# Where GpSimd issues its gathers among the additions and scatters of an edge tile

## The chip, the cores and the metric

One Trainium2 chip, one core of it. The metric is the device time of one execution in microseconds, the median of three runs. The inputs, the weights and the result lie in DRAM; the program is one launch.

## The reference

The reference is one message-passing layer of an equivariant graph network with a residual and a layer norm. There are 50000 nodes of 160 values (64 scalars and 32 vectors of three components) and, in this case, 25000 edges with four attributes. Cut to what matters:

```python
xj0, xj1 = _split(node_features[col])
m0, m1 = _tp(xj0, xj1, e0, e1, wm000, wm011, wm101, wm110)
d0, d1 = _lin(xj0, xj1, lm0, lm1)
msgs = _merge(m0 + d0, m1 + d1)
agg = jax.ops.segment_sum(msgs, row, num_segments=N)
a0, a1 = _split(agg)
x0, x1 = _split(node_features)
u0, u1 = _tp(x0, x1, a0, a1, wu000, wu011, wu101, wu110)
ud0, ud1 = _lin(x0, x1, lu0, lu1)
return node_features + _merge(u0 + ud0, u1 + ud1)
...
x = _layernorm(x + _L0_gnn_ref(x, edge_index, ...), axis=-1)
```

The products with `wu...` are linear in the aggregate `a`, so the kernel applies them to each edge's message and adds the result up per node: an edge needs the features of its source node and of its target node, and its result is added to a row of a DRAM table.

## The kernel before, in words

The edges are cut into 49 tiles of 512 (128 partitions by J = 4). For each tile all engines run a function `body(t, ...)`, the same tile on all of them up to a fixed lead: in the body t the products of tile t are computed, the inputs of tile t + 1 are turned into matmul operands (the front), the gathers of tile t + 2 are issued, and the results of tile t - 1 are scattered (the back). The bodies 0 to 2 and the last two are written out; those between run in a hardware loop with two bodies each. After the tiles a second stage adds the node's own part and normalizes the 50000 rows; it loads the accumulated table `acc`.

What each engine does in a body:

- VectorE (L770 to L812) multiplies matmul results in PSUM by operands in SBUF, in a fixed order: for each of four steps m, `vectors(3m)`, `scalars(2m)`, `vectors(3m+1)`, `both_t(2m)`, `vectors(3m+2)`, `scalars(2m+1)`, `both_t(2m+1)`. `vectors` is L790, `scalars` L776, `both_t` L799.
- GpSimd (L481 to L522) takes part of these products (`share`, L458) and adds the three components of `vectors`' result up: `add_components(t, m)`, two instructions L468 and L470, called four times in a body. The text calls them the first to the fourth additions (m = 0 to 3). They wait for `vectors(3m+2)` through `p_made`. It also splits the gathered target features in two subtractions (`rest_x`, L418 and L422, with a copy by ScalarE, L602, ahead of each), makes the edge features (L435 to L439), multiplies a mask (`mark_prior`, L477), and issues the indirect DMAs.
- An indirect gather comes as a pair: `gather(j)` for j = 0 to 3, L404 and L406, fetches one row per partition for the source node into G and one for the target node into XI. The text calls them pair 0 to 3. ScalarE's split (L602), with which the front of a body begins, waits for all four pairs of XI.
- An indirect scatter `scatter(b, j)`, j = 0 to 3, L449, adds 128 rows of UL into `acc` in DRAM. Each waits until the one before has landed (L447, semaphore `scattered`), since two of them may add to the same row. The text calls them scatter 0 to 3.
- TensorE (L988 to L1029) fills the banks for VectorE (`fill_p` L879, `fill_z` L886) and sums its products: `contract_a` L901, `sums` L923 and L929, `contract_b` L910. It runs in the order in which the code stands. `sums(u, s)` of an odd s = 2m + 1 waits at L920 for the additions m, and `fill_p(3m+5)`, for which VectorE waits, stands behind it.
- ScalarE evacuates small results from PSUM, SyncE copies rows of source features into the arena (`copy_x0`, L300) as soon as `a_used` says that TensorE is done with the buffer, and replicates operands (L266).

The order on GpSimd is written out by hand. All waits of a call stand at its start, so GpSimd's in-order queue holds everything behind a call that waits. The DMAs that GpSimd issues (gathers and scatters) go through one software queue, q0; SyncE's go through q1, ScalarE's few through q10.

`gather_start(t + 2)` copies the tile's indices into `icur` and waits once for everything that the gathers overwrite; `gather(j)` itself has no wait.

Of the kernel before, what the change touches and what calls it, by code (L numbers as in the profile page):

```python
# [108 lines left out]
def body_pos(t, back, front):  # L109
    order = [a for a in ORDER if (back and a in BACK) or (front and a in FRONT)]  # L110
    return Pos(NFRONT if isinstance(t, int) and t == 0 else t * NAUX + (2 * NFRONT - NAUX), order)
# [6 lines left out]
def build(nc, x, xT, xQ, idx, srcT, attr, wm, w000, w110, wt, wl, c_sel, c_eyeb, c_eye, c_fold, c_place, c_sum,  # L118
# [4 lines left out]
    with ctx:  # L123
# [261 lines left out]
        def _(pool):  # L385
            pool.wait_ge(tables_in, 32)

            def gather_start(f, pos=None):
                if pos:
                    pool.wait_ge(xi_in, f * 64)  # L390
                    pool.wait_ge(xj_in, f * 64)
                pool.tensor_copy(icur[:, :], idx_all[:, bass.ds(f * (2 * J), 2 * J)]).then_inc(idx_cur, 1)
                pool.wait_ge(idx_cur, f + 1)
                if pos:

                    pool.wait_ge(feat_pool, f * 3)
                    pool.wait_ge(feat_copy, f * 2)
                    pool.wait_ge(hx_done, f)
                    pool.wait_ge(rx_done, f)
                    pool.wait_ge(aux_evac, pos.after("xt"))  # L400
                pool.sem_inc(parted, 1)

            def gather(j):
                pool.indirect_dma_start(G[:, j, :], None, x,  # L404
                                        bass.IndirectOffsetOnAxis(ap=icur[:, j:j + 1], axis=0)).then_inc(xj_in, 16)
                pool.indirect_dma_start(XI[:, j, FRONT_PAD:FRONT_PAD + C], None, x,  # L406
                                        bass.IndirectOffsetOnAxis(ap=icur[:, J + j:J + j + 1], axis=0)).then_inc(xi_in, 16)
# [7 lines left out]
            def rest_x(f, step):  # L415
                if step == 0:
                    pool.wait_ge(hx_done, f + 1)
                    pool.tensor_tensor(by_group(R[:, :, :]), by_group(XI[:, :, FRONT_PAD + F0:FRONT_PAD + C]), split(SX, 0),  # L418
                                       ALU.subtract).then_inc(rx_done, 1)
                else:  # L420
                    pool.wait_ge(mx_done, f + 1)
                    pool.tensor_tensor(split(SX, 2), by_group(R[:, :, :]), split(SX, 1), ALU.subtract  # L422
                                       ).then_inc(lx_done, 1)

            def features(f, pos=None):
                pool.wait_ge(xj_in, f * 64 + 64)
                pool.wait_ge(attr_cur, f + 1)
                if pos:

                    pool.wait_ge(aux_evac, pos.after("xt"))  # L430
                a4 = acur[:, :, :].rearrange("p j (a u) -> p j a u", u=1)
                xj0 = G[:, :, 0:F0].rearrange("p j (a u) -> p j a u", a=1)
                xj1 = G[:, :, F0:C].rearrange("p j (k u) -> p j k u", k=3)
                by_a = F[:, :, 0:512].rearrange("p j (a u) -> p j a u", a=4)
                pool.tensor_tensor(by_a[:, :, :, 0:F0], xj0.to_broadcast((P, J, 4, F0)),  # L435
                                   a4.to_broadcast((P, J, 4, F0)), ALU.mult).then_inc(feat_pool, 1)
                pool.tensor_tensor(by_a[:, :, 0:3, F0:F0 + F1], xj1, a4[:, :, 3:4, :].to_broadcast((P, J, 3, F1)),
                                   ALU.mult).then_inc(feat_pool, 1)
                pool.tensor_tensor(F[:, :, 512:KF].rearrange("p j (k u) -> p j k u", k=3), xj1,  # L439
                                   a4[:, :, 0:3, :].to_broadcast((P, J, 3, F1)), ALU.mult).then_inc(feat_pool, 1)  # L440

            def scatter(b, j, pos, first=False):
                pool.wait_ge(aux_evac, pos.after(f"ud{j // 2}"))
                pool.wait_ge(sidx_made, b + 1)
                pool.wait_ge(acc_zeroed, 16 * NT)
                if not (first and j == 0):
                    pool.wait_ge(scattered, b * 64 + 16 * j)  # L447
                pool.sem_inc(parted, 1)
                pool.indirect_dma_start(acc, bass.IndirectOffsetOnAxis(ap=sidx[:, j:j + 1], axis=0), UL[:, j, :], None,  # L449
                                        compute_op=ALU.add).then_inc(scattered, 16)  # L450

            def share(t, s, par):

                pool.wait_ge(pa_in[s % 4], pa_landed(t, s))
                if s == SHARED[0]:
                    pool.wait_ge(aux_evac, a0_after(t))
                half = PA[:, s % 4, 2:4, :]
                pool.tensor_tensor(half, RX[:, par, 0:1, :].to_broadcast((128, 2, T)), half, ALU.mult).then_inc(ps_made, 1)  # L458

            def add_components(t, m, fresh):  # L460

                g = 6 * (m % 2)
                q = QB[:, m % 2, :, :]
                part = PB[:, g:g + 6, :].rearrange("p (i k) e -> p i k e", k=3)
                pool.wait_ge(p_made, t * NP + (3 * m + 3))
                if not (fresh and m < 2):
                    pool.wait_ge(q_used, t * S + (2 * m - 2))
                pool.tensor_tensor(q, part[:, :, 0, :], part[:, :, 1, :], ALU.add).then_inc(q_half, 1)  # L468
                pool.wait_ge(q_half, t * (S // 2) + (m + 1))
                pool.tensor_tensor(q, q, part[:, :, 2, :], ALU.add).then_inc(q_made, 1)  # L470

            def mark_prior(b):

                pool.wait_ge(same_made, b + 1)
                if not (isinstance(b, int) and b == 0):
                    pool.wait_ge(dup_made, b)
                pool.tensor_tensor(prior[:, :, :], same[:, :, :],  # L477
                                   earlier[:, :].rearrange("p (a e) -> p a e", a=1).to_broadcast((P, J, P)),
                                   ALU.mult).then_inc(prior_made, 1)

            def body(t, par, back, front):  # L481
                pos = body_pos(t, back, front)
                first = isinstance(t, int) and t == 1
                f, b, fresh = t + 1, t - 1, not back
                gathers = front and not (isinstance(t, int) and t + 2 >= TILES)
                scatters = back and not first
                if front:
                    rest_x(f, 0)
                    rest_x(f, 1)
                share(t, 1, par)  # L490
                share(t, 2, par)
                add_components(t, 0, fresh)
                if front:
                    features(f, pos)
                if scatters:
                    scatter(b, 0, pos)
                share(t, 3, par)
                if gathers:
                    gather_start(t + 2, pos)
                    gather(0)  # L500
                add_components(t, 1, fresh)
                if scatters:
                    scatter(b, 1, pos)
                if gathers:
                    gather(1)
                share(t, 5, par)
                if gathers:
                    gather(2)
                add_components(t, 2, fresh)
                if scatters:  # L510
                    scatter(b, 2, pos)
                if gathers:
                    gather(3)
                mark_prior(t)
                if first:
                    scatter(b, 0, pos, first)
                add_components(t, 3, fresh)
                if first:
                    for j in range(1, J):
                        scatter(b, j, pos)  # L520
                elif scatters:
                    scatter(b, 3, pos)  # L522
# [8 lines left out]
            for j in range(J):  # L531
                gather(j)
            pool.wait_ge(consts_in, NCONST)
            body(0, 0, False, True)
            body(1, 1, True, True)
            body(2, 0, True, True)
            with pool.Fori(0, (TILES - 5) // 2) as i:
                body(2 * i + 3, 1, True, True)
# [604 lines left out]
```

## Time and profile before

| | |
|---|---|
| median of 3 runs | 3215.41 us (3214.12 to 3225.42) |
| the profiled execution | 3207.29 us |
| its span in the profile | 3205.5 us |
| busy: TensorE, VectorE | 2836.3 us, 2831.7 us (88% each) |
| busy: GpSimd, ScalarE | 2484.7 us (78%), 1118.9 us (35%) |
| DMA: moved, mean rate | 668.76 MB, 209 GB/s |

The profile is of one execution on the one core. A busy share says how long instructions of an engine ran, not whether the engine set the pace. The chain of waits follows the end of the program back, at each step to what released it. In a timeline a row is start, duration, engine, line, operation, and in brackets how long the engine stood idle before it and what ended that. The durations of GpSimd's indirect DMAs are the time in which it makes the descriptors, not the transfer; the transfer ends when its semaphore is raised.

### The profile page before, as it was taken

What the parts mean: (1) busy time and instruction counts of PE and PEld (TensorE: products, weight loads), DVE (VectorE), ACT (ScalarE), POOL (GpSimd) and SP (SyncE); (2) the same over time, 40 slices, a digit from 0 to 9 for tenths busy, and PEclk for the clock granted to TensorE, in tenths of its full rate; (3) what the DMA queues carried; (4) which work ended last, traced back from release to release, by engine and by line L of the source; (5) the groups of instructions that cost most, each with busy time, mean ns of one, the idle gap of its engine ahead of it and who ended that gap; (6) DMA issues with size and microseconds to landing.
All of it is one profiled execution on the core that took longest, in us unless ns stands there. A gap on an engine that the chain in (4) does not pass through costs nothing.

```text
span 3205.5 us, 56292 instructions
## 1 busy us (share of the span) xinstructions
PE 2836.3 (88%) x19845; PEld 1064.4 (33%) x19845; DVE 2831.7 (88%) x2310; ACT 1118.9 (35%) x2757; POOL 2484.7 (78%) x1866
## 2 busy tenths in 40 slices
PE   4859999999999999999999999999999999995664
PEld 1213333333333333333333333333333333333554
DVE  3849999999998999999899999999989999994777
ACT  2313333333333333333333333323333333322667
POOL 5648888888888888888888888888888888873222
PEclk9979999999999999999999999999999999997887
DMA  9978889889898898888888889888888888986997
GB/s 299 326 204 190 194 179 200 194 182 200 185 195 186 190 201 189 195 190 192 191 183 194 190 193 199 189 186 195 188 196 183 192 192 181 202 188 242 382 337 252
DMA packets 191153, 668.76 MB, mean 209 GB/s; under 512 B 32896, under 2 KB 96384, under 8 KB 140800
## 3 DMA queue, kind: packets, MB, share of 16 engines
q1 hardware_dynamic: 136720, 586.66, 76.2%
q0 software_dynamic: 47040, 48.21, 8.5%
q10 hardware_dynamic: 7344, 33.30, 2.6%
q8 instruction: 23, 0.38, 0.0%
q14 instruction: 26, 0.21, 0.0%
HBM read 523.53 MB, written 86.70 MB: 190 GB/s over the span
## 4 chain that ended last, share of the span: by engine, by line
issue 27%; POOL 25%; PE 24%; DMA 17%; DVE 4%; ACT 2%; SPq 1%; POOLq 1%; ACTq 0%; DVEq 0%
DMA acc<-UL,sidx 8%; DMA front<-x_dram,icur 7%; POOL arena L468 7%; PE banks L901 6%; PE banks L923 5%; PE banks L886 4%; POOL front L406 4%; POOL front L404 4%; DVE arena L799 3%; POOL acc L449 2%; PE banks L982 2%; PE banks L985 2%; POOL arena L458 2%; ACT ST L613 1%; PE banks L879 1%
## 5 line engine op out<-in xcount | busy, mean ns | idle before, releaser
L799 DVE TENSOR_TENSOR arena<-banks,RX 128x3072 f32<-128x3072 f32 x392 | 1312.6, 3348 | 14.5 <-DMA RX<-RX 14.5
L790 DVE TENSOR_TENSOR arena<-banks,RX 128x1024 f32<-128x1024 f32 x588 | 716.8, 1219 | 253.0 <-PE banks L879 193.3
L923 PE MATMUL banks<-arena,sum 128*32 128x512 f32 x4704 | 759.9, 604 | 32.4 <-POOL arena L470 32.0
L901 PE MATMUL banks<-arena,weights 128*32 128x512 f32 x6272 | 759.8, 602 | 0.0
L776 DVE TENSOR_TENSOR arena<-banks,arena 128x2048 f32<-128x2048 f32 (+1 forms) x392 | 685.8, 1749 | 10.3 <-DMA arena<-xs 5.8
L929 PE MATMUL banks<-arena,weights 128*32 128x512 f32 x1176 | 554.8, 594 | 0.0
L458 POOL TENSOR_TENSOR arena<-RX,arena 128x1024 f32<-128x1024 f32 x196 | 491.3, 2517 | 19.6 <-DMA arena<-xs 18.9
L468 POOL TENSOR_TENSOR arena<-arena 128x1024 f32<-128x1024 f32 x196 | 467.9, 2387 | 24.3 <-DVE arena L790 22.5
L470 POOL TENSOR_TENSOR arena<-arena 128x1024 f32<-128x1024 f32 x196 | 464.7, 2371 | 15.4
L449 POOL DMA_INDIRECT acc<-UL,sidx x196 | 316.7, 1616 | 195.4 <-DMA acc<-UL,sidx 128.4
L886 PE MATMUL banks<-RX,weights 64*128 64x512 f32 x784 | 444.7, 648 | 22.2 <-DVE arena L799 21.7
L887 PE MATMUL banks<-XT,weights 64*128 64x512 f32 x784 | 444.8, 648 | 0.0
L923 PEld LDWEIGHTS banks<-arena,sum 128*32 128x32 f32 x4704 | 189.6, 111 | 511.1 <-issue 509.9
L613 ACT ACTIVATE front<-banks 128x512 f32<-128x512 f32 (+1 forms) x245 | 145.8, 596 | 566.0 <-PE banks L967 564.2
L901 PEld LDWEIGHTS banks<-arena,weights 128*32 128x32 f32 x6272 | 164.5, 109 | 345.2 <-issue 338.0
L404 POOL DMA_INDIRECT front<-x_dram,icur x196 | 194.4, 992 | 93.5 <-issue 49.3
L879 PE MATMUL banks<-ST,sel 32*128 32x512 bf16 x1176 | 230.1, 388 | 21.2 <-DVE arena L790 19.7
L619 ACT ACTIVATE RX<-banks 32x512 f32<-32x512 f32 x294 | 173.0, 589 | 204.5 <-PE banks L971 110.1
L406 POOL DMA_INDIRECT front<-x_dram,icur x196 | 188.6, 962 | 59.8 <-issue 59.8
L613 ACT ACTIVATE UL<-banks 128x320 f32<-128x320 f32 x196 | 85.8, 438 | 372.0 <-DMA acc<-UL,sidx 137.4
L967 PE MATMUL banks<-eye,front 128*128 128x128 f32 (+1 forms) x980 | 161.6, 289 | 26.1 <-ACT RX L619 24.1
L750 ACT ACTIVATE arena<-arena 128x160 f32<-128x160 f32 x392 | 166.6, 507 | 22.1 <-POOL arena L562 21.3
(92 smaller groups left out, 3041.8 us busy)
## 6 DMA issues: line engine op xcount, KB each, us to landing
arena<-xs SPq DMA_DIRECT2D x784, 512.0 KB, 6.4
RX<-RX SPq DMA_DIRECT2D x288, 192.0 KB, 8.1
acc<-zeros SPq DMA_DIRECT2D x49, 640.0 KB, 11.3
arena<-acc SPq DMA_DIRECT2D x49, 640.0 KB, 6.6
out_dram<-arena ACTq DMA_DIRECT2D x49, 640.0 KB, 6.6
rows<-srcT_dram SPq DMA_DIRECT2D x49, 256.0 KB, 7.2
arena<-xT_dram SPq DMA_DIRECT2D x18, 512.0 KB, 6.7
front<-xT_dram SPq DMA_DIRECT2D x15, 512.0 KB, 7.8
```

The costliest lines, as they stand in the source:

```text
L449: pool.indirect_dma_start(acc, bass.IndirectOffsetOnAxis(ap=sidx[:, j:j + 1], axis=0), UL[:, j, :], None, compute_op=ALU.add).then_inc(sca ...
L458: pool.tensor_tensor(half, RX[:, par, 0:1, :].to_broadcast((128, 2, T)), half, ALU.mult).then_inc(ps_made, 1)
L468: pool.tensor_tensor(q, part[:, :, 0, :], part[:, :, 1, :], ALU.add).then_inc(q_half, 1)
L470: pool.tensor_tensor(q, q, part[:, :, 2, :], ALU.add).then_inc(q_made, 1)
L776: dve.tensor_tensor(PA[:, b, 0:n, :], a0_bank[:, :, 0:T].to_broadcast((128, n, T)), PA[:, b, 0:n, :], ALU.mult).then_inc(pa_made, 1)
L790: dve.tensor_tensor(out, p_banks[:, :, 0:T], by, ALU.mult).then_inc(p_made, 1)
L799: dve.tensor_tensor(ZZ[:, h, :, :].rearrange("p (n k) e -> p n k e", n=2), z_banks[:, :, 0:T].rearrange("p n (k e) -> p n k e", k=1) .to_b ...
L886: pe.matmul(z_banks[:, 0, 0:T], WT[0:64, s, :], RX[0:64, par, 0, :], start=True, stop=True)
L887: pe.matmul(z_banks[:, 1, 0:T], WT[64:128, s, :], XT[64:128, par, :], start=True, stop=True).then_inc(z_filled, 1)
L901: last = pe.matmul(acc0[32 * q:32 * q + 32, 0:T], W000[:, 4 * s + i, o:o + 32], PA[:, s % 4, i, :], start=(s == 0 and half == 0), stop=False)
L923: last = pe.matmul(acc1[32 * k:32 * k + 32, 0:T], sum4[:, 28 - 4 * s:60 - 4 * s], ZZ[:, s % 2, 3 * n + k, :], start=(s == 0 and n == 0), s ...
L929: last = pe.matmul((acc1, acc0)[n][96:128, 0:T], W110[:, c, 32 * n:32 * n + 32], QB[:, (c // 2) % 2, c % 2, :], start=(c == 0 and n == 0), ...
```

## The change

GpSimd's order of calls in a body is changed. Before, pair 0 stands in front of the second additions, pair 1 behind them and scatter 1, pair 2 in front of the third additions, pair 3 behind them and scatter 2. After, pairs 0 and 1 stand in front of the second additions, pair 2 behind them and scatter 1, pair 3 in front of the third additions, and none behind scatter 2. All calls stay, none is altered.

```diff
                 if gathers:
                     gather_start(t + 2, pos)
                     gather(0)
+                    gather(1)
                 add_components(t, 1, fresh)
                 if scatters:
                     scatter(b, 1, pos)
                 if gathers:
-                    gather(1)
+                    gather(2)
                 share(t, 5, par)
                 if gathers:
-                    gather(2)
+                    gather(3)
                 add_components(t, 2, fresh)
                 if scatters:
                     scatter(b, 2, pos)
-                if gathers:
-                    gather(3)
                 mark_prior(t)
```

## Rows read from the trace of the kernel before

**Rows 1.** The page: busy times, and the chain that ended last by engine and line.

```profile
PE 2836.3 (88%) x19845; PEld 1064.4 (33%) x19845; DVE 2831.7 (88%) x2310; ACT 1118.9 (35%) x2757; POOL 2484.7 (78%) x1866
...
issue 27%; POOL 25%; PE 24%; DMA 17%; DVE 4%; ACT 2%; SPq 1%; POOLq 1%; ACTq 0%; DVEq 0%
DMA acc<-UL,sidx 8%; DMA front<-x_dram,icur 7%; POOL arena L468 7%; PE banks L901 6%; PE banks L923 5%; PE banks L886 4%; POOL front L406 4%; POOL front L404 4%; DVE arena L799 3%; POOL acc L449 2%; PE banks L982 2%; PE banks L985 2%; POOL arena L458 2%; ACT ST L613 1%; PE banks L879 1%
```

**Rows 2.** GpSimd's timeline: scatter 2 of the bodies 2 and 46.

```profile
260.16 1.63 POOL L449 DMA_INDIRECT acc<-UL,sidx  x1 [0.16 <-issue]
...
2784.36 1.63 POOL L449 DMA_INDIRECT acc<-UL,sidx  x1
```

**Rows 3.** GpSimd's lines, 260 to 2784.3 us: busy, mean ns; idle, releasers.

```profile
L449 POOL DMA_INDIRECT acc<-UL,sidx x176 | 285.0, 1619 | 120.4 <-DMA acc<-UL,sidx 94.9 <-issue 18.1 <-ACT RX L613 1.3
...
L418 POOL TENSOR_TENSOR front<-front,SX 128x384 f32<-128x384 f32 x44 | 52.5, 1194 | 28.8 <-ACT SX L602 28.8
L422 POOL TENSOR_TENSOR SX<-front,SX 128x384 bf16<-128x384 f32 x44 | 40.3, 915 | 46.7 <-ACT SX L602 46.7
```

**Rows 4.** GpSimd's timeline, an undisturbed body, from scatter 3 to the next.

```profile
1361.85 1.62 POOL L449 DMA_INDIRECT acc<-UL,sidx  x1 [2.44 <-DMA acc<-UL,sidx]
...
1365.06 0.92 POOL L422 TENSOR_TENSOR SX<-front,SX 128x384 bf16<-128x384 f32 x1 [0.63 <-ACT SX L602]
...
1405.59 1.63 POOL L449 DMA_INDIRECT acc<-UL,sidx  x1 [0.15 <-issue]
...
1409.77 1.30 POOL L477 TENSOR_TENSOR prior<-same,earlier 128x512 f32<-128x512 f32 x1
1411.02 2.39 POOL L468 TENSOR_TENSOR arena<-arena 128x1024 f32<-128x1024 f32 x1
1413.49 2.36 POOL L470 TENSOR_TENSOR arena<-arena 128x1024 f32<-128x1024 f32 x1
1418.88 1.62 POOL L449 DMA_INDIRECT acc<-UL,sidx  x1 [3.03 <-DMA acc<-UL,sidx]
```

**Rows 5.** The chain in order of time, around two bodies' ends.

```profile
1405.59 12.46 DMA acc<-UL,sidx
...
1580.08 13.06 DMA front<-x_dram,icur
```

**Rows 6.** GpSimd's timeline, a body with late gathers, to its scatter 2.

```profile
1576.86 1.63 POOL L449 DMA_INDIRECT acc<-UL,sidx  x1
...
1590.54 1.62 POOL L449 DMA_INDIRECT acc<-UL,sidx  x1 [3.42 <-DMA acc<-UL,sidx]
1593.78 0.90 POOL L418 TENSOR_TENSOR front<-front,SX 128x384 f32<-128x384 f32 x1 [1.62 <-ACT SX L602]
1596.10 0.91 POOL L422 TENSOR_TENSOR SX<-front,SX 128x384 bf16<-128x384 f32 x1 [1.42 <-ACT SX L602]
...
1636.60 1.63 POOL L449 DMA_INDIRECT acc<-UL,sidx  x1 [0.17 <-issue]
```

**Rows 7.** TensorE's timeline: the sums behind the second and the third additions.

```profile
1505.11 0.63 PE L923 MATMUL banks<-arena,sum 128*32 128x512 f32 x3 [0.33 <-POOL arena L470]
...
1519.11 0.63 PE L923 MATMUL banks<-arena,sum 128*32 128x512 f32 x3 [0.63 <-POOL arena L470]
```

**Rows 8.** VectorE's timeline: vectors(8) and vectors(11) of the same body.

```profile
1507.98 1.23 DVE L790 TENSOR_TENSOR arena<-banks,RX 128x1024 f32<-128x1024 f32 x1 [0.68 <-PE banks L879]
...
1521.97 1.23 DVE L790 TENSOR_TENSOR arena<-banks,RX 128x1024 f32<-128x1024 f32 x1 [0.64 <-PE banks L879]
```

**Rows 9.** Stretch of 44 periods: PE, PEld, DVE, ACT, POOL busy; clock; DMA; GB/s.

```profile
260.16:2784.36 2524.20, 2388.96 (x16949) 818.14 (x16941) 2357.58 (x1234) 834.83 (x2068) 2171.88 (x1364) 0.99 0.87 191
```

**Rows 10.** Packets of GpSimd's queue, 1425.5 to 1428.5, then 2841 to 2844 us.

```profile
q0 software_dynamic: 144, 0.08, 21.2%
...
q0 software_dynamic: 144, 0.08, 20.7%
```

**Rows 11.** GpSimd's timeline: scatter 2 of the body 47, which has no gathers.

```profile
2835.25 1.59 POOL L449 DMA_INDIRECT acc<-UL,sidx  x1 [0.16 <-issue]
```

**Rows 12.** A stretch right behind a late gather, columns as in rows 9.

```profile
1591.00:1600.00 9.00, 6.73 (x35) 2.24 (x35) 4.51 (x4) 4.38 (x14) 5.97 (x5) 0.81 1.02 224
```

## The prediction

> **What bounds the kernel now.** I read the busy shares and the chain of waits first [rows 1]. No engine is full: TensorE and VectorE are busy 88%, GpSimd 78%. Yet GpSimd and DMA together hold 42% of the chain, and the two largest DMA entries are the scatter into acc and the gather into front, both of GpSimd's queue. So I went to GpSimd's timeline. A body is one tile of 512 edges; I number its scatters 0 to 3. Scatter 2 starts at 260.16 in the body t = 2 and at 2784.36 in t = 46 [rows 2]: 44 periods in 2524.2 us, 57.37 us each. This is what the sum is made against.
>
> In a period GpSimd stands still at few places only [rows 3]: before its scatters (120.4 us over 44 bodies, 94.9 of it for the scatter before to land) and before the two subtractions of rest_x (28.8 and 46.7 us). An undisturbed body shows the loop [rows 4]: scatter 3 starts at 1361.85, all that follows runs without a gap worth naming (the second subtraction waits 0.63 us), and scatter 2 starts at 1405.59, **43.74 us** later. From there to scatter 3 it is 13.29 us, of which work (scatter, pair of gathers 3, mark_prior, the two fourth additions, up to 1415.85) is 10.26; the rest is a wait for scatter 2 to land. The chain names it: 12.46 us from scatter 2's start to its landing, and 0.8 until scatter 3 starts [rows 5].
>
> In other bodies the loop has a second closing point: pair 3, issued last at 1580.08, lands 13.06 us later [rows 5]; ScalarE's split and rest_x wait for it. There rest_x waits 1.62 and 1.42 us, and scatter 3 to scatter 2 takes 46.06 us (1590.54 to 1636.60) in place of 43.74 [rows 6].
>
> So the period is 43.74 for GpSimd's row of work, plus late gathers, plus scatter 2 to scatter 3. The late gathers cost 28.8/44 = 0.65 and 46.7/44 - 0.63 = 0.43, together **1.08 us** a body [rows 3, 4]. What is left of 57.37 is **12.55**; the other way, 10.26 + 94.9/44 = 12.4. I take 12.5.
>
> **The change, part by part.** Nothing is added or removed; a pair is two indirect gathers. GpSimd issues the same 8 gathers, 4 scatters and additions per body, in another order. Only its own DMA queue is reordered; SyncE and ScalarE issue theirs from the same places.
>
> *Pair 3 from behind scatter 2 to in front of the third additions.* It now leaves where pair 2 left. The third additions (4.8 us, as the fourth from 1411.02 to 1415.85 [rows 4]), scatter 2 (1.63) and its own 2.55 no longer lie between, so it leaves some 9 us earlier against scatter 2 and should have landed before ScalarE asks. This returns the 1.08 us a body, and no more: rest_x's 0.63 us is the round trip through ScalarE and stays. What is late next is scatter 2.
>
> *One more pair between scatter 3 and scatter 2.* Every pair is now ahead of scatter 2. A pair costs, from the end of scatter 2 (1405.59 + 1.63) to mark_prior at 1409.77, **2.55 us** [rows 4]. The 43.74 becomes 46.29. Behind scatter 2 the work shrinks by the same 2.55, but scatter 3 waits there for the landing, so the time given back only lengthens that wait.
>
> *Second and third additions 2.55 us later (pair 1 stands in front of both).* TensorE's sums wait for them already, 0.33 us after the second and 0.63 after the third [rows 7], and VectorE then waits 0.68 for TensorE [rows 8]. So TensorE, VectorE and, through a_used, SyncE's copies are tied to these additions and slip with them: the traffic around scatter 2 keeps its place relative to it. The wait in front of the second sums grows to about 2.9 us. I cost it at nothing: VectorE is busy 2357.58/44 = 53.6 us a period [rows 9], its stalls would come to 2.55 + 0.68 + 0.64 = 3.9, and 57.5 is below the new period. If that cover is gone, the excess over 58.8 is the price. The fourth additions, no longer behind pair 3, would wait about 1 us for VectorE; scatter 3 waits longer anyway, so nothing.
>
> *Scatters 0 and 1, share 5, mark_prior* keep their durations. Scatter 1 comes 2.55 us later, scatter 2 keeps its distance to it and never waited for it: nothing.
>
> **The unknown: how fast scatter 2 lands** with no gather behind it. Upper end: 13.68 us from scatter 2 to scatter 3, at 1576.86 and 1590.54 [rows 6]. Lower end: scatter 3 has no gather behind it; issued at 1418.88 [rows 4], its 144 packets are over by 1428.5 [rows 10], 9.6 us, with 0.8 makes 10.4. Lower still, in the body t = 47, which has no gathers at all, scatter 2 starts at 2835.25 [rows 11] and its 144 packets are over by 2844 [rows 10], 8.75, with 0.8 makes 9.55. I keep 12.5: scatter 2 with all copies in their places is the nearest row, while scatter 3 and body 47 meet SyncE's copies at another point.
>
> The Trainium skill (DMA: Bandwidth & Descriptors, section on queues, rings and completion order) says that an engine takes descriptors of a ring in order and that the semaphore's write lands only after every earlier write of that engine, across its queues; by it a gather queued behind does not hold a scatter back, and 12.5 stands. By the row of scatter 3 it would be 10.4 and the kernel about 25 us faster. No row before settles it; this is the main rival below.
>
> **Sum.** 43.74 + 2.55 + 12.5 = 58.79 us a period, 1.42 more than 57.37. Times 44 is 62.5, and 2.55 once, for the first scatter 2: **+65 us**. The profiled execution took 3207.3 and would take 3272; the median of the runs is 8 us above it, so I forecast **3280**.
>
> **Rivals.** *Scatter 2 lands sooner (faster).* The point of decision is 57.37 - 46.29 = 11.1 us from scatter 2 to scatter 3. At 10.4 the period is 56.7: 44 x -0.68 + 2.55 = -27, 3188. At 9.55 it is 55.8: -66, 3150. For it: the two scatters without gathers behind them [rows 10, 11]. Against: in those the copies run at other points. Chance 0.17.
>
> *It cancels (no change).* The landing shrinks by about 1.4 us, what the pair costs less what late gathers gave: 3215, within 3199 to 3231 (0.5%, about what a measurement of this kernel can tell from no change). For it: half of the gap between the two kinds of rows. Chance 0.15.
>
> *GpSimd's order costs more than the one pair (slower still).* The longer wait lets TensorE's clock fall: after a late gather 1591 to 1600 had a mean of 0.81 against 0.99 over the loop [rows 9, 12]. From the third sums to VectorE it would delay at most the 2.9 us that this stretch takes (1505.11 to 1507.98 is its like [rows 7, 8]), which the wait for scatter 2 hides, until it reaches the first additions of the next body; 0.5 to 1 us a body would be left, 3302 to 3324. Chance 0.08.
>
> *That the change does nothing* I leave out: GpSimd runs in order, and a pair moved past a scatter is in another place.
>
> **How the numbers follow.** Forecast 0.60, slower still 0.08, no change 0.15, faster 0.17. Slower by over 0.5%: 0.68. With 12.0 to 13.2 for the unknown the forecast alone reaches from 3258 to 3311. Down to 3200 the range takes in the whole of no change and leaves out the faster end.
>
> **What would show it.** Right: period near 58.8; rest_x's first subtraction no longer waits for ScalarE's split; scatter 3's wait for scatter 2 grows from 2.2 to about 4.8 us; the wait of TensorE for the additions in front of the second sums grows to about 2.9. Wrong: scatter 2 to scatter 3 well under 12.5 us, late gathers still in the chain, or additions waiting for VectorE before the second or third pair.

## The result, and the profile after

The changed kernel takes **3281.35 us** (median of 5 runs, 3278.66 to 3287.88) against 3215.41 for the kernel before on the same chip: the ratio of the runs is **1.019** [1.017, 1.022] (of the medians alone 1.021). The profiled execution took 3278.66 us with a span of 3276.9, which is 71.4 more than before. In the code of after, the lines of TensorE, VectorE and ScalarE have numbers smaller by one (L922 is L923 of before); those of GpSimd quoted here are the same.

GpSimd's timeline after the change, scatter 2 of the bodies 2 and 46:

```profile
264.06 1.62 POOL L449 DMA_INDIRECT acc<-UL,sidx  x1 [0.15 <-issue]
...
2857.93 1.62 POOL L449 DMA_INDIRECT acc<-UL,sidx  x1 [0.16 <-ACT front L612]
```

These are 44 periods in 2593.87 us, **58.95 us** each. Before it was 57.37 [rows 2]: 44 x 1.58 = 69.5 of the 71.4 us lie in these bodies.

The page of after, with the busy times, the chain by engine, and three costly groups (busy, mean ns, idle before and its releaser):

```profile
PE 2846.7 (87%) x19845; PEld 1071.4 (33%) x19845; DVE 2829.2 (86%) x2310; ACT 1114.1 (34%) x2757; POOL 2485.1 (76%) x1866
...
issue 30%; POOL 26%; PE 22%; DMA 11%; DVE 7%; SPq 2%; ACT 2%; POOLq 1%; DVEq 0%; ACTq 0%
...
L789 DVE TENSOR_TENSOR arena<-banks,RX 128x1024 f32<-128x1024 f32 x588 | 716.4, 1218 | 327.0 <-PE banks L878 316.9
L922 PE MATMUL banks<-arena,sum 128*32 128x512 f32 x4704 | 766.9, 608 | 128.6 <-POOL arena L470 120.5
...
L468 POOL TENSOR_TENSOR arena<-arena 128x1024 f32<-128x1024 f32 x196 | 468.8, 2392 | 99.8 <-DVE arena L789 98.2
```

The same three groups on the page of before:

```profile
L790 DVE TENSOR_TENSOR arena<-banks,RX 128x1024 f32<-128x1024 f32 x588 | 716.8, 1219 | 253.0 <-PE banks L879 193.3
L923 PE MATMUL banks<-arena,sum 128*32 128x512 f32 x4704 | 759.9, 604 | 32.4 <-POOL arena L470 32.0
...
L468 POOL TENSOR_TENSOR arena<-arena 128x1024 f32<-128x1024 f32 x196 | 467.9, 2387 | 24.3 <-DVE arena L790 22.5
```

The busy times hardly moved, so no work was added; it is waits that grew, and they pass a delay around. TensorE's sums wait for GpSimd's additions (32.0 to 120.5 us), VectorE for TensorE (193.3 to 316.9), and GpSimd's additions for VectorE (22.5 to 98.2). DMA's share of the chain fell from 17% [rows 1] to 11%.

GpSimd's lines of after, 262.7 to 2850 us, to be read beside [rows 3]:

```profile
L468 POOL TENSOR_TENSOR arena<-arena 128x1024 f32<-128x1024 f32 x175 | 417.8, 2387 | 73.0 <-DVE arena L789 71.5
...
L449 POOL DMA_INDIRECT acc<-UL,sidx x176 | 282.7, 1606 | 122.1 <-DMA acc<-UL,sidx 98.5 <-issue 17.9 <-ACT front L612 1.3
...
L418 POOL TENSOR_TENSOR front<-front,SX 128x384 f32<-128x384 f32 x44 | 56.0, 1273 | 7.0 <-ACT SX L601 7.0
L422 POOL TENSOR_TENSOR SX<-front,SX 128x384 bf16<-128x384 f32 x44 | 40.4, 918 | 67.4 <-ACT SX L601 67.4
```

The first subtraction of rest_x waits 7.0 us in all in place of 28.8: the late gathers are gone. But the wait of the scatters for the one before is 98.5/44 = 2.24 us a body, as it was (2.16), and the second subtraction waits 67.4/44 = 1.53 us in place of 1.06.

The reason is that the bodies are now of two kinds. Of the 43 bodies t = 3 to 45, 26 look like this one (GpSimd's timeline, from scatter 2):

```profile
1620.36 1.63 POOL L449 DMA_INDIRECT acc<-UL,sidx  x1 [0.16 <-issue]
1621.44 1.84 POOL L477 TENSOR_TENSOR prior<-same,earlier 128x512 f32<-128x512 f32 x1
1624.59 2.38 POOL L468 TENSOR_TENSOR arena<-arena 128x1024 f32<-128x1024 f32 x1 [1.30 <-DVE arena L789]
...
1631.91 1.60 POOL L449 DMA_INDIRECT acc<-UL,sidx  x1 [2.49 <-DMA acc<-UL,sidx]
...
1635.44 0.92 POOL L422 TENSOR_TENSOR SX<-front,SX 128x384 bf16<-128x384 f32 x1 [0.98 <-ACT SX L601]
```

and 17 like this one, from its second additions to those of the next body (same view):

```profile
1542.31 2.40 POOL L468 TENSOR_TENSOR arena<-arena 128x1024 f32<-128x1024 f32 x1
...
1561.31 1.63 POOL L449 DMA_INDIRECT acc<-UL,sidx  x1 [0.16 <-ACT front L612]
...
1566.49 2.39 POOL L468 TENSOR_TENSOR arena<-arena 128x1024 f32<-128x1024 f32 x1 [2.23 <-DVE arena L789]
...
1571.49 1.60 POOL L449 DMA_INDIRECT acc<-UL,sidx  x1 [0.17 <-issue]
...
1577.34 0.92 POOL L422 TENSOR_TENSOR SX<-front,SX 128x384 bf16<-128x384 f32 x1 [2.88 <-ACT SX L601]
...
1601.36 2.41 POOL L468 TENSOR_TENSOR arena<-arena 128x1024 f32<-128x1024 f32 x1
```

In the first, scatter 3 waits for scatter 2 to land. In the second it doesn't wait; the fourth additions wait for VectorE and rest_x for ScalarE. TensorE's timeline shows what separates them, at the sums behind the second additions (1547.30 belongs to the second kind; 1606.35 is in the body that leads to 1620.36):

```profile
1547.30 1.08 PE L922 MATMUL banks<-arena,sum 128*32 128x512 f32 x3 [2.10 <-POOL arena L470]
...
1606.35 0.63 PE L922 MATMUL banks<-arena,sum 128*32 128x512 f32 x3 [2.10 <-POOL arena L470]
```

and the windows of 4 us from there (columns as in [rows 9]):

```profile
1547.00:1551.00 4.00, 3.70 (x17) 0.90 (x18) 0.72 (x1) 0.00 (x0) 3.24 (x4) 0.57 1.01 227
1606.30:1610.30 4.00, 3.95 (x29) 1.45 (x32) 1.55 (x2) 0.60 (x1) 3.33 (x3) 1.00 1.03 230
```

The wait was 0.33 before [rows 7] and is 2.10 in both. Behind it the granted clock is 0.57 in one window, which is near its lower level of 1.2 GHz, and 1.00 in the other.

So a body can be closed by either of **two loops**. *The scatter loop*: in the 26 bodies, scatter 2 to scatter 3 is 12.67 us on the mean, and the row from scatter 3 to the next scatter 2 behind them 46.24: 58.9. *The additions' loop* can be added up from the rows of the second kind, with VectorE's `vectors(8)` and ScalarE's second split between them:

```profile
1551.86 1.23 DVE L789 TENSOR_TENSOR arena<-banks,RX 128x1024 f32<-128x1024 f32 x1 [4.14 <-PE banks L878]
```

```profile
1576.12 0.59 ACT L612 ACTIVATE XT<-banks 64x512 f32<-64x512 f32 x1 [1.50 <-PE banks L958]
1576.74 0.52 ACT L601 ACTIVATE SX<-front 128x384 bf16<-128x384 f32 x1
```

From the second additions over TensorE's sums to `vectors(8)` it is 9.55 us (1542.31 to 1551.86); through VectorE's gapless row and ScalarE's queue, where the split stands behind an evacuation that waits for TensorE, to the second subtraction 25.48 (to 1577.34); and over GpSimd's row back to the second additions 24.02 (to 1601.36): 59.05. At full clock the first leg is 7.85 and this loop 57.4. Both loops come out near 59.0 here, and so the two kinds of bodies take the same time.

### The profile page after: what moved, and what is told of

Its sections match the earlier page's. It is cut to its first block, busy times and chain, and to the rows that moved or that the text cites. A ratio compares the mean times of both kernels' runs of the same rounds, so it can differ in the third digit from the quotient of the medians.

```text
span 3276.9 us, 56292 instructions
## 1 busy us (share of the span) xinstructions
PE 2846.7 (87%) x19845; PEld 1071.4 (33%) x19845; DVE 2829.2 (86%) x2310; ACT 1114.1 (34%) x2757; POOL 2485.1 (76%) x1866
## 4 chain that ended last, share of the span: by engine, by line
issue 30%; POOL 26%; PE 22%; DMA 11%; DVE 7%; SPq 2%; ACT 2%; POOLq 1%; DVEq 0%; ACTq 0%
DMA acc<-UL,sidx 9%; POOL arena L468 7%; PE banks L922 6%; PE banks L900 5%; POOL front L404 4%; DVE arena L798 4%; PE banks L885 3%; POOL front L406 3%; POOL arena L458 3%; DVE arena L789 2%; POOL acc L449 2%; POOL arena L470 2%; PE banks L878 1%; PE banks L981 1%; POOL front L418 1%
## 5 line engine op out<-in xcount | busy, mean ns | idle before, releaser
L789 DVE TENSOR_TENSOR arena<-banks,RX 128x1024 f32<-128x1024 f32 x588 | 716.4, 1218 | 327.0 <-PE banks L878 316.9
L922 PE MATMUL banks<-arena,sum 128*32 128x512 f32 x4704 | 766.9, 608 | 128.6 <-POOL arena L470 120.5
L900 PE MATMUL banks<-arena,weights 128*32 128x512 f32 x6272 | 758.8, 602 | 0.0
L928 PE MATMUL banks<-arena,weights 128*32 128x512 f32 x1176 | 575.0, 613 | 0.0
L468 POOL TENSOR_TENSOR arena<-arena 128x1024 f32<-128x1024 f32 x196 | 468.8, 2392 | 99.8 <-DVE arena L789 98.2
L470 POOL TENSOR_TENSOR arena<-arena 128x1024 f32<-128x1024 f32 x196 | 463.8, 2367 | 15.4
L922 PEld LDWEIGHTS banks<-arena,sum 128*32 128x32 f32 x4704 | 190.0, 111 | 604.2 <-issue 525.5
L404 POOL DMA_INDIRECT front<-x_dram,icur x196 | 193.2, 986 | 91.7 <-issue 59.9
```

The costliest lines, as they stand in the source:

```text
L789: dve.tensor_tensor(out, p_banks[:, :, 0:T], by, ALU.mult).then_inc(p_made, 1)
L900: last = pe.matmul(acc0[32 * q:32 * q + 32, 0:T], W000[:, 4 * s + i, o:o + 32], PA[:, s % 4, i, :], start=(s == 0 and half == 0), stop=False)
L922: last = pe.matmul(acc1[32 * k:32 * k + 32, 0:T], sum4[:, 28 - 4 * s:60 - 4 * s], ZZ[:, s % 2, 3 * n + k, :], start=(s == 0 and n == 0), s ...
L928: last = pe.matmul((acc1, acc0)[n][96:128, 0:T], W110[:, c, 32 * n:32 * n + 32], QB[:, (c // 2) % 2, c % 2, :], start=(c == 0 and n == 0), ...
```

## The experiments

Orders are written with g0 to g3 for the pairs, a1 and a2 for the second and third additions, c1 and c2 for scatters 1 and 2, s for share 5 and m for mark_prior. Before: g0 a1 c1 g1 s g2 a2 c2 g3 m. After: g0 g1 a1 c1 g2 s g3 a2 c2 m. A period is the time from scatter 2 of the body 2 to that of the body 46, over 44. Ratios are to runs of the kernel before on the same chip; its medians on the three chips were 3190.83, 3216.79 and 3220.65. In the kernels below, lines behind the edit are a few numbers higher (L924, L791, L800 and L603 are L923, L790, L799 and L602 of before).

| label | order, other edit | ratio | scatter 2 of bodies 2, 46 | period |
|---|---|---|---|---|
| e1_pair3_alone | g0 a1 c1 g1 s g2 g3 a2 c2 m | 1.027 [1.024, 1.031] | 263.27, 2865.36 | 59.14 |
| e2_pair1_alone | g0 g1 a1 c1 s g2 a2 c2 g3 m | 1.016 [1.013, 1.019] | 259.21, 2813.17 | 58.04 |
| e3_scatter2_early | g0 a1 c1 g1 s g2 c2 a2 g3 m | 1.015 [1.012, 1.018] | 254.63, 2808.11 | 58.03 |
| e4_scatter2_early_pairs_early | g0 g1 a1 c1 g2 s c2 g3 a2 m | 1.063 [1.060, 1.066] | 259.01, 2963.25 | 61.46 |
| r1_changed_again | the changed kernel | 1.021 [1.019, 1.023] | 258.91, 2857.91 | 59.07 |
| f_pair3_in_front_of_scatter2 | g0 a1 c1 g1 s g2 a2 g3 c2 m | 1.031 [1.025, 1.038] | 259.96, 2865.82 | 59.22 |
| g_targets_first | before, targets first | 0.988 [0.986, 0.991] | 259.97, 2761.07 | 56.84 |
| h_fill_in_front_of_sums | e4's, fill_p ahead of sums | 1.047 [1.045, 1.049] | 255.32, 2929.81 | 60.78 |
| i_sources_behind_scatter2 | targets first, g0 a1 c1 g1 s a2 c2 g2 g3 m | 0.969 [0.966, 0.972] | 251.64, 2692.12 | 55.47 |
| j_no_pair_in_front | targets first, a1 c1 g0 g1 s a2 c2 g2 g3 m | 0.966 [0.963, 0.970] | 250.40, 2683.00 | 55.29 |
| k_changed_targets_first | after, targets first | 1.020 [1.017, 1.024] | 257.79, 2852.37 | 58.97 |

**One half of the change at a time.** Pair 3 alone is moved to in front of the third additions:

```diff
                 if gathers:
                     gather(2)
+                if gathers:
+                    gather(3)
                 add_components(t, 2, fresh)
                 if scatters:
                     scatter(b, 2, pos)
-                if gathers:
-                    gather(3)
                 mark_prior(t)
```

> Pair 3 alone is moved: it stands behind pair 2, in front of the third additions; pairs 0, 1 and 2 stand as in the kernel before, so the second additions are not delayed and the third are, by one pair. Theory (the row of work from scatter 3 to scatter 2, plus the landing of scatter 2): one more pair lies on that row, 43.74 + 2.55 + 12.5 = 58.8 us a body, about 3280 us, the same as the changed kernel. Rival (the delay of the second additions, through TensorE's wait, its clock and VectorE, is what costs): that delay is absent and the late gathers are gone, so under 3215 us, down to 3170.

Measured 1.027, period 59.14. Scatter 3 to scatter 2 is 47.15 us on the mean, scatter 2 to scatter 3 11.97, of which 11.16 is the landing. This half alone brings the whole loss; by the ratio it is somewhat more than the change's (the period is 0.2 us longer). The scatter loop is not all of it. TensorE waits 3.0 us here for the third additions, and in 27 of the 43 bodies the granted clock falls behind that wait (0.68 or less over the 4 us from there). Those bodies take 59.57 us on the mean, the other 16, with the clock at 1.00, 58.41 (46.21 from scatter 3 to scatter 2, and 12.20).

Pair 1 alone is moved to in front of the second additions:

```diff
                     gather(0)
+                if gathers:
+                    gather(1)
                 add_components(t, 1, fresh)
                 if scatters:
                     scatter(b, 1, pos)
-                if gathers:
-                    gather(1)
                 share(t, 5, par)
```

> Pair 1 alone is moved: it stands behind pair 0, in front of the second additions; pair 2 and pair 3 stand as in the kernel before. The second additions come one pair (2.55 us) later, the third do not, and the same three pairs lie between scatter 3 and scatter 2. Theory (row of work plus landing of scatter 2): 43.74 + 12.5 and the late gathers as before, 3215 us within 20. Rival (the delay of the second additions costs): TensorE's wait in front of its sums grows to 2 to 3 us, its clock falls there in part of the bodies, and the time is near that of the changed kernel, 3260 to 3290.

Measured 1.016. The theory had no change, so it missed; the rival's 3260 to 3290 us, over the 3215 of before, are 1.014 to 1.023, so by the ratio the rival held. GpSimd's lines of this kernel, 262.7 to 2700 us:

```profile
L449 POOL DMA_INDIRECT acc<-UL,sidx x168 | 271.9, 1618 | 27.2 <-issue 23.6
...
L422 POOL TENSOR_TENSOR SX<-front,SX 128x384 bf16<-128x384 f32 x42 | 38.7, 920 | 121.7 <-ACT SX L603 121.7
```

No scatter waits for another any more (27.2 us, nearly all of it issue), and still the kernel is slower. What waits is the second subtraction, 121.7/42 = 2.9 us a body. One body of it, on GpSimd, then TensorE and VectorE:

```profile
1520.17 2.39 POOL L468 TENSOR_TENSOR arena<-arena 128x1024 f32<-128x1024 f32 x1
...
1553.51 0.92 POOL L422 TENSOR_TENSOR SX<-front,SX 128x384 bf16<-128x384 f32 x1 [2.89 <-ACT SX L603]
...
1577.51 2.40 POOL L468 TENSOR_TENSOR arena<-arena 128x1024 f32<-128x1024 f32 x1
```

```profile
1525.15 0.63 PE L924 MATMUL banks<-arena,sum 128*32 128x512 f32 x3 [2.12 <-POOL arena L470]
```

```profile
1528.02 1.23 DVE L791 TENSOR_TENSOR arena<-banks,RX 128x1024 f32<-128x1024 f32 x1 [2.46 <-PE banks L880]
```

This is the additions' loop by itself at full clock: 7.85 (1520.17 to 1528.02) + 25.49 (to 1553.51) + 24.00 (to 1577.51) = 57.34 us. Of the 43 bodies 27 have the short first leg, in the other 16 the clock falls behind the wait and the leg is 9.5. The first take 57.45 us from scatter 2 to scatter 2, the others 59.06: 16 x 1.61 = 26 of the 51 us that this kernel loses lie in the bodies with the fallen clock. In the kernel before, one pair less stands in the last leg: by this estimate the loop was 57.34 - 2.55 = 54.8 long, below the period of 57.37, so it closed nothing there.

**Taking the scatter off the path.** Scatter 2 goes ahead of the third additions, first with the pairs where they were before:

```diff
                     gather(2)
-                add_components(t, 2, fresh)
                 if scatters:
                     scatter(b, 2, pos)
+                add_components(t, 2, fresh)
                 if gathers:
                     gather(3)
```

> Only scatter 2 is moved, from behind the third additions to in front of them; all pairs stand as in the kernel before. Theory: 4.85 us of work more lie between scatter 2 and scatter 3 and 4.85 less in front, so scatter 3 no longer waits for the landing; the body falls to GpSimd's own work, 54.0 us, plus the late gathers of pair 3, 55.5 to 57.4 us, 3135 to 3215 us, below the kernel before. Rival (the delay of additions costs): the third additions come 1.9 us later, TensorE waits 2.5 us for them and the time rises, 3240 or more.

Measured 1.015: the wait for scatter 2 is gone (it lands 5.9 us before scatter 3 starts), and the third additions, 1.93 us later behind scatter 2's issue, hold TensorE up in its place, 2.4 us at the third sums. In 11 of the 43 bodies the clock falls there; they take 59.22 us, the others 57.64. The theory that the landing alone sets the period fell here. Then with the pairs in front as well:

```diff
                     gather(0)
+                if gathers:
+                    gather(1)
                 add_components(t, 1, fresh)
                 if scatters:
                     scatter(b, 1, pos)
                 if gathers:
-                    gather(1)
-                share(t, 5, par)
-                if gathers:
                     gather(2)
-                add_components(t, 2, fresh)
+                share(t, 5, par)
                 if scatters:
                     scatter(b, 2, pos)
                 if gathers:
                     gather(3)
+                add_components(t, 2, fresh)
                 mark_prior(t)
```

> The changed kernel's order of pairs, and scatter 2 in front of pair 3 and the third additions. Theory: scatter 3 does not wait for scatter 2 and no gather is late, so neither closing point of the kernel before is left; what is left is the way from the third additions through VectorE to the first additions of the next body (23.6 us) and back on GpSimd (30.0 + 2.55 + 1.93 = 34.5 us), 58.1 us, about 3250 us, below the changed kernel's 3281. Rival (the delay of the additions costs one for one): second additions 2.55 and third 4.5 us later than in the kernel before, 3281 us or more.

Measured 1.063. GpSimd's lines of it, 262.7 to 2963 us:

```profile
L468 POOL TENSOR_TENSOR arena<-arena 128x1024 f32<-128x1024 f32 x176 | 420.8, 2391 | 198.3 <-DVE arena L791 196.5
L449 POOL DMA_INDIRECT acc<-UL,sidx x175 | 283.7, 1621 | 28.6 <-issue 21.7 <-ACT RX L620 3.5
```

Again no scatter waits, and it is the slowest kernel of all. In 36 of the 43 bodies the clock falls behind the third sums, and they take 61.71 us; the 7 in which it does not fall there still take 60.16. So late additions cost time by themselves, and the clock adds to it.

**The scatter loop by itself.** The changed kernel was run again on this chip beside it:

> The changed kernel itself, on the chip and against the runs of before that the next three are compared with. The first measurement gave a ratio of 1.019 (1.017 to 1.022); the same is expected here, with part of the bodies in which TensorE's clock falls in front of the second sums.

Measured 1.021. Pair 3 is put between the third additions and scatter 2, so that no addition comes later than before, and scatter 2 comes 2.55 us later:

```diff
                 add_components(t, 2, fresh)
-                if scatters:
-                    scatter(b, 2, pos)
                 if gathers:
                     gather(3)
+                if scatters:
+                    scatter(b, 2, pos)
                 mark_prior(t)
```

> Pair 3 stands behind the third additions and in front of scatter 2, all else as in the kernel before: no addition is delayed, only scatter 2, by one pair. Theory (several loops close through GpSimd's row, the slowest sets the body; one of them is scatter 3 to scatter 2 plus the landing): that loop alone grows to 43.74 + 2.55 + 12.0 = 58.3 us, ratio 1.010 to 1.022. Rival (only the delay of the additions costs): late gathers become rarer and nothing else changes, ratio 0.980 to 1.000.

Measured 1.031, more than expected. The row grew as the scatter loop says: in the bodies that are not long, scatter 3 to scatter 2 is 46.20 us, where the sum has 46.29. But scatter 2 to scatter 3 is 11.50 there, and these 27 bodies take 57.69, only 0.3 more than the 57.37 of before. The other 16 take 59.9 to 63.7 us, most with `vectors(8)` about 1 us later behind the second additions and more waits for ScalarE, and they hold most of the loss. In these TensorE's clock falls at another place: it waits for the second subtraction of rest_x (104.7 us in this kernel's 44 periods, 4.7 the longest, where the kernel before has 15.4), and the granted clock from 16 to 28 us behind scatter 2 is 0.66 on the mean, against 0.98 in the 27. How much of their length is the clock's was not separated. So f shows the longer row; that the scatter loop alone is enough for the loss is not shown by it. The nearest to that are the 16 bodies of e1 at full clock, with 58.41.

**The late gathers.** All targets (XI) are fetched first, the sources (G) last, in the places of before:

```diff
-            def gather(j):
-                pool.indirect_dma_start(G[:, j, :], None, x,
-                                        bass.IndirectOffsetOnAxis(ap=icur[:, j:j + 1], axis=0)).then_inc(xj_in, 16)
-                pool.indirect_dma_start(XI[:, j, FRONT_PAD:FRONT_PAD + C], None, x,
-                                        bass.IndirectOffsetOnAxis(ap=icur[:, J + j:J + j + 1], axis=0)).then_inc(xi_in, 16)
+            def gather(n):
+                for m in (2 * n, 2 * n + 1):
+                    if m < J:
+                        pool.indirect_dma_start(XI[:, m, FRONT_PAD:FRONT_PAD + C], None, x,
+                                                bass.IndirectOffsetOnAxis(ap=icur[:, J + m:J + m + 1], axis=0)
+                                                ).then_inc(xi_in, 16)
+                    else:
+                        pool.indirect_dma_start(G[:, m - J, :], None, x,
+                                                bass.IndirectOffsetOnAxis(ap=icur[:, m - J:m - J + 1], axis=0)
+                                                ).then_inc(xj_in, 16)
```

> The kernel before with its eight gathers in another order at the same four places: the four of the target nodes (XI, which ScalarE's split at the front of the next body waits for) at the first two places, the four of the source nodes (G, needed some 15 us later) at the last two. No addition and no scatter moves. Theory: the late gathers go (1.08 us a body) and nothing else changes, 56.2 us a body, ratio 0.983 to 0.990. Rival (late gathers cost nothing, since another wait takes their place): 0.995 to 1.005.

Measured 0.988. Scatter 3 to scatter 2 is 43.75 us in the mean body, the undisturbed 43.74 of [rows 4]. The lines of this kernel (262.7 to 2700 us; its GpSimd lines are higher by five):

```profile
L423 POOL TENSOR_TENSOR front<-front,SX 128x384 f32<-128x384 f32 x43 | 64.2, 1494 | 0.0
L427 POOL TENSOR_TENSOR SX<-front,SX 128x384 bf16<-128x384 f32 x43 | 39.3, 914 | 27.8 <-ACT SX L608 27.8
```

The late gathers had been worth 1.2%, and they could be had without moving a pair. The same edit in the changed kernel:

> The changed kernel's four places, with the target gathers first and the source gathers last. Theory: late gathers have no part in the changed kernel's time, so the ratio stays at 1.015 to 1.025. Rival (they still hold it in part of the bodies): 1.010 or less.

Measured 1.020: no gain, so late gathers have no part in the changed kernel.

**Can TensorE's hold be passed?** e4's order, with the fill for which VectorE waits ahead of the sums that wait for the additions:

```diff
                         contract_a(u, v)
+                        fill_p(t, 3 * m + 2, par, fresh)
                         sums(u, v)
...
-                    fill_p(t, 3 * m + 2, par, fresh)
+                    if m == 0:
+                        fill_p(t, 2, par, fresh)
```

> The order of the fourth kernel (pairs early, scatter 2 in front of pair 3 and the third additions, 6.3% slower than before), and on TensorE one step moved: the fill that VectorE waits for (vectors 5, 8 and 11) stands in front of the sums that wait for GpSimd's additions, no longer behind them. Theory (that kernel was slow because the delayed additions hold TensorE and through it VectorE, and the loop closes there): the hold is gone for delays up to 3 us, scatter 3 waits for nothing, and the body falls to GpSimd's own row or VectorE's work, 54.6 to 57 us, ratio 0.95 to 0.99. Rival (its loss comes from the gathers and scatters on the DMA queues): the ratio stays at 1.05 to 1.07.

Measured 1.047: far from the gain, just short of what the rival gave, and 1.6 points below e4. TensorE, then VectorE, in one body:

```profile
1539.96 0.63 PE L924 MATMUL banks<-arena,sum 128*32 128x512 f32 x3 [2.58 <-POOL arena L470]
...
1541.32 1.14 PE L924 MATMUL banks<-arena,sum 128*32 128x512 f32 x3
```

```profile
1545.15 3.36 DVE L800 TENSOR_TENSOR arena<-banks,RX 128x3072 f32<-128x3072 f32 x1 [3.12 <-PE banks L888]
```

The wait moved on by one step: TensorE still stands 2.58 us at the sums, and now `fill_z` is what stands behind them. The clock falls there as well, in 34 of the 43 bodies (the second row above takes 1.14 us in place of 0.63); they take 61.09 us, the others 59.59.

**Both loops shortened.** Targets first, and the pairs with the sources behind scatter 2, where no addition stands behind them but the fourth, and scatter 3 has been waiting anyway:

```diff
                 share(t, 5, par)
-                if gathers:
-                    gather(2)
                 add_components(t, 2, fresh)
                 if scatters:
                     scatter(b, 2, pos)
                 if gathers:
+                    gather(2)
+                if gathers:
                     gather(3)
```

> Target gathers first, as in the kernel with targets first, at the first two places; the four source gathers all behind scatter 2. So a pair less lies in front of the third additions and on the row from scatter 3 to scatter 2. Theory (the slowest of the loops through GpSimd sets the body): the scatter loop falls to 43.74 - 2.4 + 13.1 = 54.4 us, the loop of the third additions by 2.4, that of the second stays, GpSimd's own work is 54.6; 55 us a body, ratio 0.960 to 0.975. Rival (another pair behind scatter 2 makes it, or the gathers, land later and gives the gain back): 0.985 or more.

Measured 0.969: scatter 2 lands 6.5 us before scatter 3 starts, and the sums wait 3.1 us in the whole program. Last, pair 0 behind the second additions too:

```diff
                     gather_start(t + 2, pos)
-                    gather(0)
                 add_components(t, 1, fresh)
                 if scatters:
                     scatter(b, 1, pos)
                 if gathers:
+                    gather(0)
+                if gathers:
                     gather(1)
```

> As the one before, and the first two target gathers stand behind the second additions and scatter 1 as well: no gather is in front of the second additions. Theory: the loop of the second additions falls by 2.3 us, but GpSimd's own work, 54.6 us, is then the slowest: no further gain beyond 0.5%, ratio 0.955 to 0.970. Rival (it was the second additions that held the body): 1 to 2% below the one before.

Measured 0.966, the same as i within the intervals. The window of its 44 periods (columns as in [rows 9]):

```profile
250.40:2683.00 2432.60, 2360.48 (x16952) 816.74 (x16954) 2350.11 (x1233) 828.72 (x2071) 2167.90 (x1364) 1.00 0.92 198
```

VectorE is busy 2350.11 of 2432.60 us and the clock is 1.00: little is left for GpSimd's order to give. Both kernels beat the one before and the changed one.

## Why the prediction was right in its size, and where it was not

- *The pair in front of scatter 2, 2.55 us.* It held. Scatter 3 to scatter 2 is 46.24 us behind the 26 bodies at full clock, where the sum had 46.29; the mean over all is 47.26.
- *Late gathers, 1.08 us returned.* It held: 28.8 us became 7.0, and k shows nothing left to gain. That "rest_x's 0.63 stays" held in the 26 bodies (0.67) and not in the 17 (2.91): the second subtraction waits 1.53 us on the mean.
- *The landing of scatter 2, 12.5 us with the wait.* Where SyncE's copy of RX starts together with scatter 2, the landing took 11.97 us before (35 bodies, with a gather behind the scatter) and 11.87 after (26 bodies, none behind); the difference is inside the spread of 0.5 to 0.6. The Trainium skill's rule (DMA: Bandwidth & Descriptors, section "Queues, rings and completion order"), that a completion is written after the earlier writes of its engine, agrees with these numbers: what was queued behind did not matter. The main rival's reason, the missing gather, fell with it. The rows it stood on had the copies elsewhere, as was said against it.
- *"The traffic around scatter 2 keeps its place."* It held in those 26 bodies and failed in 17: there TensorE is later behind the fall of the clock, the copy comes 1.62 us after scatter 2, and the landing takes 8.38 us. So the wait of scatter 3 did not grow to 4.8. It is 3.6 in the 26 bodies, where the fourth additions take up another 1.3 by their own wait, 0.2 in the 17, and 2.24 on the mean.
- **The step that failed: the later additions, costed "at nothing".** VectorE's busy time with its three stalls (57.5) was compared with the new period. That the result was under it by 1.3 us said only that VectorE is not full. The loop through the second additions passes over GpSimd's own row, TensorE, VectorE and ScalarE's queue. It is 57.4 us at full clock, which the scatter loop covers, and 59.05 where the clock falls, which it does not: that closes 17 of the 43 bodies. By itself (e2) this loop makes the kernel slower by 1.6%, with no scatter waiting.
- *The price of the clock.* This was a rival of 0.08, placed at the third sums, with 0.5 to 1 us a body on top. The clock did fall, at the second sums, in 17 of 43 bodies, behind a wait of 2.4 us on the mean (2.9 was expected), and here it cost nothing more: from scatter 2 to the next, a body at full clock takes 58.90 us on the mean and one with the fall 58.96, because the later copy lets scatter 2 land sooner. In other orders it cost more than the rival had: a body with the fall is 1.2 us longer than one without in e1, and 1.5 to 1.6 us in e2, e3, e4 and h. In the kernel before, g, i and j the clock stayed at 1.00 behind the second and the third sums of all 43 bodies, where TensorE waits 0.62 us or less on the mean.

So the sum, 58.79 against 58.95 us measured, came out near because the scatter loop that it followed was sized rightly in 26 bodies, and because the loop that it left out happened to close at the same length in the other 17. That is luck: over all 43 the two terms are 47.26 and 11.66 in place of 46.29 and 12.5, and the misses of 0.97 and 0.84 cancel. Either half of the change alone (e1, e2), and opening one loop alone (e3), still made the kernel slower by 1.5% to 2.7%.

Open stay: why the clock falls behind a wait of 2.10 us in some bodies and not in others, and how much of the long bodies of f is the clock's.

## What to carry to other kernels

In an engine that runs in order, one instruction lies in several loops at once; add up each loop that passes through the place where something is put, not only the one that closes now, and look at the second longest before calling a delay free. A wait that has a margin in one loop (here the issue of gathers behind a scatter that is still landing) is the place for work without a deadline. When a transfer is late, first ask which of its parts is needed first: the order inside the group of gathers gave 1.2% without moving the group, and with the right places 3.4%.

## What the runs showed of the hardware that was not expected

The landing of one scatter of the same size depends strongly on where other transfers start. SyncE issues its copy of RX twice in a body, 6.28 us apart. The table has the time from scatter 2's start to the last raise of `scattered`, by the time from that start to the issue of the second RX copy (bodies 3 to 45, means):

| kernel | second RX copy after scatter 2, us | bodies | landing, us |
|---|---|---|---|
| e1 | -2.33 | 43 | 11.16 |
| before; after; g | 0.0 | 35; 26; 43 | 11.97; 11.87; 12.31 |
| before | 0.63 | 8 | 10.52 |
| after | 1.62 | 17 | 8.38 |
| e2 | 2.56; 4.18 | 27; 16 | 6.28; 7.99 |
| e3 | 4.86 | 43 | 10.32 |
| h | 6.88 | 43 | 7.78 |
| e4 | 7.31 | 43 | 6.56 |

SyncE's timelines show two of these places, against scatter 2 at 1620.36 in after and at 1593.95 in e2:

```profile
1620.37 1.80 SPq L266 DMA_DIRECT2D RX<-RX  x3
```

```profile
1596.52 1.80 SPq L266 DMA_DIRECT2D RX<-RX  x3
```

With the copy 2.56 us behind the scatter the landing takes about half of what it takes with the copy at the same time; with a copy later still the landing is not shorter (6.56 to 10.32 us). The order of the calls differs between these kernels too, so that the copy alone does it is not shown. The Trainium skill says (same page and section) that each DMA engine takes turns between the queues that have work. Such turns are not seen right behind the scatter: in the first 6 us from 1620.36 in after, SyncE's queue q1 took 99.6% of the 16 engines' time and GpSimd's q0 moved no packet, while in the first 6 us from 1593.95 in e2 q0 moved 144. Whether q0 had packets ready in the first case is not shown. And TensorE's granted clock fell to 0.57 over 4 us behind a wait of only 2.10 us in one body, and stayed at 1.00 behind an equal wait in the next.
